# Moving the front of a state-space layer into the feed-forward stage of the sequence before it

**Trace summary.** How to read it: one execution, slowest core, us unless ns; L and a number is a source line. 1 busy time by engine, 2 the same in 40 slices (tenths; PEclk the granted TensorE clock), 3 DMA queues, 4 the chain that set the end, 5 groups by cost and what they waited for, 6 DMA issues and landing times.

```text
span 3930.8 us, 58912 instructions
## 1 busy us (share of the span) xinstructions
PE 3268.8 (83%) x22402; PEld 2239.9 (57%) x22402; DVE 2816.5 (72%) x5072; ACT 2015.3 (51%) x4658; POOL 799.3 (20%) x644
## 2 busy tenths in 40 slices
PE   2558989798898989889788998979889898988877
PEld 1335656566565655656556565655656565565555
DVE  5687687867778686777868778776877868677622
ACT  2346455554645546455554645555464555645432
POOL 1313050310405022040401305031040502204000
PEclk8779999998999989999998999989999899999987
DMA  5112141413314131241313214041321413123110
GB/s 196 62 59 90 47 132 44 140 55 104 104 46 132 44 125 70 73 135 46 113 63 111 84 52 152 20 142 52 112 96 46 132 44 130 65 83 119 46 41 17
DMA packets 205692, 336.50 MB, mean 86 GB/s; under 512 B 23968, under 2 KB 175008, under 8 KB 190688
## 3 DMA queue, kind: packets, MB, share of 16 engines
q1 hardware_dynamic: 205408, 332.72, 24.7%
HBM read 311.66 MB, written 20.97 MB: 85 GB/s over the span
## 4 chain that ended last, share of the span: by engine, by line
PE 51%; DVE 25%; ACT 11%; issue 5%; POOL 3%; SPq 3%; DMA 2%; DVEq 0%; POOLq 0%; ACTq 0%
PE ps L869 8%; DVE region_x L1483 6%; PE ps L638 5%; PE ps L930 4%; PE ps L619 4%; PE ps L815 3%; PE ps L796 3%; POOL region_x L1262 3%; DVE region_x L1463 3%; SPq L330 2%; PE ps L784 2%; PE ps L650 2%; DVE nm L1504 2%; ACT ps L1041 2%; PE ps L829 2%
## 5 line engine op out<-in xcount | busy, mean ns | idle before, releaser
L1262 POOL TENSOR_TENSOR region_x<-region_x 128x512 f32<-128x512 f32 x512 | 645.3, 1275 | 218.5 <-DVE region_x L1483 217.9
L1254 POOL TENSOR_TENSOR region_x<-region_x 128x512 f32<-128x512 f32 x128 | 162.9, 1272 | 2585.8 <-DMA rows_of_dt<-region_x 2506.0
L1041 ACT ACTIVATE ps<-region_x,aneg 128x255 f32<-128x255 f32 x1024 | 444.5, 473 | 407.0 <-DVE region_x L1483 312.5
L1483 DVE TENSOR_TENSOR_SCAN region_x<-ps,region_x 128x512 f32<-128x512 f32 x512 | 614.4, 1213 | 28.4 <-ACT ps L1041 26.6
L1504 DVE TENSOR_REDUCE nm<-ps 128x4 f32<-128x1024 f32 x256 | 306.7, 1218 | 43.5 <-PE ps L619 38.7
L869 PE MATMUL ps<-xTy,wide 128*128 128x256 f32 x1280 | 334.2, 420 | 0.0
L1347 DVE TENSOR_TENSOR xh<-ps,xh 128x512 f32<-128x512 f32 x80 | 55.2, 690 | 368.3 <-PE ps L930 162.2
L1605 DVE TENSOR_REDUCE rmax<-ps 128x4 f32<-128x1024 f32 x128 | 153.7, 1222 | 203.0 <-PE ps L796 201.6
L869 PEld LDWEIGHTS ps<-xTy,wide 128*128 128x128 f32 x1280 | 264.5, 212 | 50.1 <-issue 7.0
L1168 ACT ACTIVATE region_y<-ps,rmax 128x256 f32<-128x256 f32 x512 | 234.9, 482 | 64.9 <-DVE rmax L1605 64.9
L619 PE MATMUL ps<-region_y 64*128 64x256 f32 x1024 | 171.8, 475 | 114.6 <-DVE VP L1590 52.4
(11 more groups left out here) (247 smaller groups left out, 6642.7 us busy)
## 6 DMA issues: line engine op xcount, KB each, us to landing
region_x<-rows_of_dt SPq DMA_DIRECT2D x1024, 128.0 KB, 2.9
wide<-in_wgate SPq DMA_DIRECT2D x16, 1280.0 KB, 5.3
wide<-in_wup SPq DMA_DIRECT2D x16, 1280.0 KB, 8.1
down<-in_wmoe SPq DMA_DIRECT2D x16, 1280.0 KB, 5.6
wide<-in_wq SPq DMA_DIRECT2D x16, 1024.0 KB, 4.9
wide<-in_wk SPq DMA_DIRECT2D x16, 1024.0 KB, 7.8
wide<-in_wv SPq DMA_DIRECT2D x16, 1024.0 KB, 10.0
down<-in_wo SPq DMA_DIRECT2D x16, 1024.0 KB, 8.5
```

The lines of the kernel that those rows point to most:

```text
L1041: last = f(ps[:, 1 + 2 * (k % 2), half * T + 1:(half + 1) * T], dt_rep[k % SLOTS][:, 1:T], ACT.Exp, scale=aneg[:, k, half:half + 1])
L1262: nc.gpsimd.tensor_tensor(hbuf[k % HSLOTS], hbuf[k % HSLOTS], csb, ALU.mult).then_inc(hc_ready, 1)
L1483: nc.vector.tensor_tensor_scan(flat(hbuf[k % HSLOTS]), ps[:, 1 + 2 * (k % 2), :], flat(hbuf[k % HSLOTS]), 0.0, ALU.mult, ALU.add).then_inc ...
```

**Old kernel.**

| what | before |
|---|---|
| median of three runs | 3932.6 us |
| the profiled execution: its time, its span | 3932.63 us, 3930.8 us |
| TensorE matmul busy | 3268.8 us (83%) |
| VectorE busy | 2816.5 us (72%) |
| ScalarE busy | 2015.3 us (51%) |
| Pool busy | 799.3 us (20%) |
| mean granted TensorE clock | 0.924 |
| chain that ended last: TensorE, VectorE, ScalarE, issue | 51%, 25%, 11%, 5% |

**Task.**

```python
xz = x @ W_in                                  # 256 -> 2 * 512
xin, z = split(xz, 2)
xc = silu(causal_depthwise_conv(xin, conv_w, conv_b))     # 4 taps
dt, Bm, Cm = split(xc @ W_xproj, [64, 80])     # low rank, B and C
dt = softplus(dt @ W_dt + b_dt)
# for every step t:  h = exp(dt * A) * h + dt * B * xc ;  y = sum(h * C)   (16 states)
y = (y + xc * Dp) * silu(z)
out = y @ W_out
...
# then, for the same sequence: sparse attention over the context, quantised FFN (256 -> 1024 -> 256),
# and in the second layer: self attention, cross attention, mixture of experts
x = layernorm(x + L0_attn(x)); x = layernorm(x + L0_xattn(x, ctx, itok)); x = layernorm(x + L0_ffn(x))
x = layernorm(x + L1_attn(x)); x = layernorm(x + L1_xattn(x, ctx));       x = layernorm(x + L1_ffn(x))
```

**Change tried.** For every sequence but the first, `conv_products`, `conv_half`, `gates`, `dt_rank`, `softplus_parts` and the low rank run inside `ffn` of the sequence before; the first sequence does them alone ahead of the merged order. The convolution has another form: ScalarE writes four scaled products per tile straight from PSUM (the last tap into `conv`, three into `taps`), and Pool adds the three to `conv`; the copy `xin` and the twelve VectorE instructions are gone. VectorE's softplus work (`dt_half`) is done for half 0 in the FFN and for half 1 in `mamba`. C and B follow the FFN's last matmul. Buffers that must outlive the FFN lie in 5,632 elements from `EARLY` on, PSUM banks of the FFN's second part are other ones, and the `ORDER` lists are new. The diff, cut to its core (removed pieces that come back in the new functions are left out):

```diff
 
 
 ORDER = {
-    "sp": (131, "x9 y1 x1 y1 x1 y2 x16 y1 x6 y1 x38"),
...
+    "sp": (123, "x17 y1 x1 y1 x1 y1 x23 y3 x29"),
+    "pe": (61, "y3 x1 y10 x1 y5 x1 y6 x1 y4 x1 y8 x1 y8 x2 y3 x3 y2 x1 y2 x3 y1 x1 y1 x4 y1 x1 y2 x1 y1 x2 y1 x1 y1 "
+        "x1 y1 x3 y1 x3 y1 x2 y2 x2 y1 x2 y1 x1 y3 x1 y1 x2 y1 x2 y1 x1 y4 x1 y2 x2 y2 x1 y1 x1 y1 x2 y1 x4 "
...
+X_STEPS = 55
+DT_STEPS = 6
+A_STEPS = 5
...
-        RX, RY = 12816, 9216
+        EARLY = 11792
+        RX, RY = EARLY + 5632, 9216
+        xc, zs, conv = in_x(EARLY, (M, T)), in_x(EARLY + 1024, (M, T)), in_x(EARLY + 2048, (M, T))
+        taps = [in_x(EARLY + 3072 + 512 * k, (2, T)) for k in range(TAPS - 1)]
+        yT, csb = in_x(2048, (M, T)), in_x(EARLY + 5120, (2, T))
+        bsb = in_x(1536, (2, T))
+        dtr = in_x(4096, (T,))
+        sp_x, sp_e, sp_l = conv, in_x(EARLY + 3072, (M, T)), in_x(EARLY + 4096, (M, T))
+        sp_u = in_x(0, (M, T))
...
@@ -371,6 +372,8 @@
                         sp.wait_ge(decay_ready, at(i, UNITS, k - SLOTS + 1))
                     spread_rows(i, 0, k, dt_rep[k % SLOTS]).then_inc(rep_dt[k % SLOTS], 16)
                     yield
+                    if k == 4:
+                        sp.wait_ge(cnt_ps, at(i, 4, 4))
...
+            def projected(i, n):
+                for m in (2 * n, 2 * n + 1):
+                    for k in range(KD):
+                        last = mm(bank(n)[:, m % 2, :], W["win"][:, k, m * P:(m + 1) * P],
+                                  xTx[:, k, :], start=(k == 0), stop=(k == KD - 1))
+                last.then_inc(xz, 1)
+
+            def low_rank(i):
+
+                yield
+                for k in range(M):
+                    pe.wait_ge(silu_x, at(i, 2, k // 2 + 1))
+                    last = mm(ps[0:RANK + 2 * NS, 0, 0:T], W["wx"][:, k, :], xc[:, k, :], start=(k == 0), stop=(k == M - 1))
+                last.then_inc(xdbl, 1)
...
+            def c_and_b(i):
+
                 yield
                 pe.wait_ge(silu_z, i + 1)
+                pe.wait_ge(dtr_sb, i + 1)
+                pe.wait_ge(dt_x, at(i, 2, 2))
                 for half in range(2):
-                    last = mm(bank(2)[:, half, :], W["rep"][RANK:RANK + 2 * NS, 2 + half, :],
+                    last = mm(bank(1)[:, half, :], W["rep"][RANK:RANK + 2 * NS, 2 + half, :],
                               dtr[RANK:RANK + 2 * NS, :], start=True, stop=True)
                 last.then_inc(xdbl, 1)
                 yield
-                pe.wait_ge(c_sb, i + 1)
                 for half in range(2):
                     last = mm(bank(2)[:, half, :], W["rep"][RANK:RANK + 2 * NS, half, :],
                               dtr[RANK:RANK + 2 * NS, :], start=True, stop=True)
...
+            def mamba(i):
                 yield from counts_by_key(i)
                 for n in range(UNITS // 4):
                     yield
                     if n == 0:
                         pe.wait_ge(dt_x, at(i, 2, 1))
+                        if i:
+                            pe.wait_ge(X.sum_read, at(i - 1, 3, 3))
                     if n == 4:
                         pe.wait_ge(y_done, at(i, 2, 1))
                     pe.wait_ge(hc_ready, at(i, UNITS, 4 * n + 4))
...
             def ffn(i):
+                more = i + 1 < B
+                for n in range(2):
+                    yield
+                    if more:
+                        if n == 0:
+                            pe.wait_ge(xT_loaded, at(i + 1, 16, 16))
+                            pe.wait_ge(X.sum_read, at(i, 3, 2))
+                        projected(i + 1, n)
...
+                if more:
+                    pe.wait_ge(taps_sb, at(i + 1, 2, 2))
...
@@ -699,29 +698,40 @@
                             last = mm(ps[:, 2 * tt + half, :], qT[:, k, tt * P:(tt + 1) * P],
                                       w1q[:, k, half * 512:(half + 1) * 512], start=(k == 0), stop=(k == KD - 1))
                     last.then_inc(f_h_ps, 1)
-                if i + 1 < B:
+                yield
+                if more:
                     pe.wait_ge(f_h, at(i, TT, 2))
+                    projected(i + 1, 2)
+                    projected(i + 1, 3)
+                    yield from low_rank(i + 1)
+                    pe.wait_ge(silu_z, i + 2)
                     yield from counted(i + 1, 0, 2)
                 else:
-                    yield from [None] * 2
-                for tt in range(TT):
-                    yield
+                    yield from [None] * 6
+                for tt, b in enumerate((3, 2)):
+                    yield
+                    if more and tt == 0:
+                        pe.wait_ge(cnt_sb, at(i + 1, 4, 2))
                     pe.wait_ge(f_q, at(i, 4, tt + 3))
                     for k in range(KF):
-                        last = tr(ps[:, tt, :].bitcast(BF16).rearrange("p (k t) -> p k t", t=P)[:, k, :],
+                        last = tr(ps[:, b, :].bitcast(BF16).rearrange("p (k t) -> p k t", t=P)[:, k, :],
                                   qb[:, tt, k * P:(k + 1) * P], W["identb"][:])
                     last.then_inc(f_qT_ps, 1)
                 for tt in range(TT):
                     yield
+                    if more and tt == 0:
+                        pe.wait_ge(dt_x, at(i + 1, 2, 1))
...
                 last.then_inc(X.sum_ps, 1)
-                if i + 1 < B:
-                    yield from counted(i + 1, 2, 3)
+                if more:
+                    yield from c_and_b(i + 1)
+                    yield from counted(i + 1, 2, 4)
+                    yield from counts_turned(i + 1)
                 else:
-                    yield
+                    yield from [None] * 4
...
@@ -934,6 +944,14 @@
             def all_first():
                 for _ in counted(0, 0, 4):
                     pass
+                pe.wait_ge(xT_loaded, 16)
+                for n in range(3):
+                    projected(0, n)
+                pe.wait_ge(cnt_sb, 4)
+                projected(0, 3)
+                for piece in (low_rank, c_and_b, counts_turned):
+                    for _ in piece(0):
+                        pass
                 for i in range(B):
                     yield from mamba(i)
                     yield from latent(i)
...
-                    f(xin[:, 2 * half:2 * half + 2, TAPS - 1:], bank(half), ACT.Copy)
+            def conv_products(i, half):
+                act.wait_ge(xz, at(i, 4, half + 1))
+                if half:
+                    act.wait_ge(conv_sum, at(i, 6, 3))
+                for j in range(2):
+                    m = 2 * half + j
+                    f(conv[:, m, :], bank(half)[:, j, :], ACT.Identity, bias=W["convb"][:, m:m + 1],
+                      scale=W["convw"][:, m, TAPS - 1:TAPS])
+                    for k in range(TAPS - 1):
+                        late = TAPS - 1 - k
+                        last = f(taps[k][:, j, late:T], bank(half)[:, j, 0:T - late], ACT.Copy,
+                                 scale=W["convw"][:, m, k:k + 1])
+                last.then_inc(taps_sb, 1)
+
+            def gates(i):
                 table(SILU_SET)
                 act.wait_ge(xz, at(i, 4, 4))
                 f(zs, ps[:, 2:4, :].rearrange("p a (b t) -> p (a b) t", t=T), ACT.Silu).then_inc(silu_z, 1)
-                yield
+
+            def conv_half(i, half):
+                table(SILU_SET)
+                act.wait_ge(conv_sum, at(i, 6, 3 * half + 3))
+                f(xc[:, 2 * half:2 * half + 2, :], conv[:, 2 * half:2 * half + 2, :], ACT.Silu).then_inc(silu_x, 1)
+
+            def dt_rank(i):
                 act.wait_ge(xdbl, at(i, 3, 1))
                 f(dtr[0:RANK + 2 * NS, :], ps[0:RANK + 2 * NS, 0, 0:T], ACT.Copy).then_inc(dtr_sb, 1)
...
+
+            def c_copy(i):
+                act.wait_ge(xdbl, at(i, 3, 2))
+                f(csb, bank(1), ACT.Copy).then_inc(c_sb, 1)
                 act.wait_ge(xdbl, at(i, 3, 3))
                 f(bsb, bank(2), ACT.Copy).then_inc(b_sb, 1)
+
+            def softplus_parts(i, half):
+                ms = slice(2 * half, 2 * half + 2)
+                table(EXP_LN)
+                act.wait_ge(dt_ps, at(i, 2, half + 1))
+                for m in (2 * half, 2 * half + 1):
+                    last = f(sp_x[:, m, :], bank(half)[:, m % 2, :], ACT.Identity, bias=W["bdt"][:, m:m + 1])
+                last.then_inc(dt_x, 1)
+                act.wait_ge(dt_x, at(i, 2, half + 1))
+                f(sp_e[:, ms], sp_x[:, ms], ACT.Abs).then_inc(dt_abs, 1)
+                act.wait_ge(dt_abs, at(i, 2, half + 1))
+                f(sp_e[:, ms], sp_e[:, ms], ACT.Exp, scale=-1.0).then_inc(dt_exp, 1)
+                act.wait_ge(dt_exp, at(i, 2, half + 1))
+                f(sp_l[:, ms], sp_e[:, ms], ACT.Ln, bias=onec[:, 0:1]).then_inc(dt_ln, 1)
+
+            def mamba(i, c, before):
+                if i:
+                    rstd_guess_of(X, i - 1, before, 5)
+                    before.close()
-                    if k == 0:
```

(156 more changed lines are left out.)

57 lines of the change are left out of this document (3 added, 54 removed), and 12 rows, old and new, of the table ORDER.

**Forecast.** The prediction took TensorE and VectorE, the two busiest engines, to bound the kernel in turn. Fifteen handovers at 4 us save 60 us, less about 3 us for the first sequence: 57 us, so 3875 us, range 3795 to 3950.

**After the run.** Faster: a run takes 2.7% less time than it did.

| what | before | after |
|---|---|---|
| median of four runs | 3932.84 us (3928.22 to 3936.11) | 3824.81 us (3822.11 to 3828.33) |
| the profiled execution: its time, its span | 3932.63 us, 3930.8 us | 3828.33 us, 3826.5 us |
| TensorE matmul busy | 3268.8 us | 3238.3 us |
| VectorE busy | 2816.5 us | 2824.9 us |
| ScalarE busy | 2015.3 us | 2083.5 us |

The changed kernel takes 0.9725 of the time (95% interval 0.9712 to 0.9739): 108 us less, where 57 us were forecast.

The account below looks back on a forecast made before the run.

Parts of the forecast that it names:

- the head shrinks by more than the FFN grows: Head to FFN: 7.7 us of TensorE in-projection moves; what finds no idle slot lengthens the FFN as the head shortens.
- some 4.9 us of slots: FFN stretch: TensorE idles 4.2 and 0.7 us there, so slots take in some 4.9 of the in-projection's 7.7 us.
- the term of 4 us for each of 15 handovers: Between sequences: each of the 15 handovers gets 4 us shorter, 60 us in all.
- The clock: TensorE's clock, 0.79 in the head and 1.00 in the FFN's first part, was left out of the sum.
- a relief of VectorE: Head of the layer: taking the convolution off VectorE frees 5.3 us of it a sequence.
- The first sequence: Program start: it pays about 3 us more, its convolution being a chain over ScalarE and Pool with nothing beside it.
- strongest way to the other side: FFN has no room: each grows by the head's loss and 3 us more, giving 3978 us; slower had chance 0.21.

**Why the time fell by 108 us where 57 us were forecast.**

The stages of one period are named here as follows: the head runs from the end of one FFN's last matmul to the first scan of the next sequence, then come the scans, the middle (up to the next FFN's first matmul) and the FFN. The front is what must be done before the first scan: in-projection, convolution, low rank, dt and softplus, and the rows that are read back.

**The main cause: the front of the state-space layer no longer stands between two sequences.** With the front moved into the FFN and the convolution left in its old form on VectorE, the kernel took 3771.5 us, 155 us less than the 3926.6 us of the kernel before in the same runs. With the move kept for in-projection and convolution, but low rank, softplus, C and B put back behind the FFN, it took 3962.7 us, and nothing was left of the gain. The front ends with dt's way to HBM and back as replicated rows, and that is off the path too: over the run VectorE's products waited 8.8 us for these rows before, 0.2 us in the changed kernel and 35.9 us with low rank and softplus put back. In the chain that ended last the shares of Pool, the DMA queue and DMA fell from 3%, 3% and 2% to 0%, 0% and 1%. In the changed kernel the first scan comes 23.9 us after the FFN's last matmul, before it came 39.6 us after it; VectorE's last wait ahead of it is now for the tail of the other stream's mixture of experts.

**The new form of the convolution is a loss, not part of the gain.** In the kernel before it made the time 123 us longer (4049.4 for 3926.6 us). In the changed kernel, going back to the old form made it shorter: 0.9613 of the kernel before where the change has 0.9725. Taking 5.8 us of multiply-adds a sequence (12 of 481 ns) off VectorE freed nothing there: VectorE was busy 174.9 us a period before and 175.8 after, since six of its instructions wait for Pool's six additions, 5.9 us together. With these additions cut to almost nothing the kernel took 3749.1 us. They cost more than VectorE's time: TensorE idled 3.30 and 1.68 us ahead of the FFN for VectorE, and the sixteen matmuls behind that took 6.18 us, at a granted clock of 0.59 over that stretch, where they took 3.67 us at 1.00 with the additions cut.

**Where the forecast was right.** It said that the head shrinks by more than the FFN grows, and that the net is the idle time of TensorE that gets filled, some 4.9 us of slots, of which it counted 4 us. Idle time of TensorE fell by 4.6 us (30.7 to 26.1 us) in the period shown, one from the middle of the run. The direction was right, and the time lay in the range. That 4 and 4.6 us lie so close is luck, as the idle time was not filled where the forecast had it.

**Where it missed: the term of 4 us for each of 15 handovers.** It measured 7.97 us on the mean of the fifteen periods (7.6 us on the mean of the thirteen without the first and the last), and three things are in it.

- The slots were sought in the wrong stage. The forecast counted 4.2 + 0.7 us of idle TensorE around the start of the FFN and in it. There it was not filled: the middle and the FFN together had 9.8 us of idle TensorE before and 10.2 us after. TensorE idled most in the scans, 17.8 of 70.1 us, where VectorE was full (67.7 us). The work of the other stream that left the head went there: that stage became 6.5 us longer and its idle time 5.3 us less.
- The clock was left out of the sum. TensorE's busy time for the same matmuls fell by 2.1 us in the period shown, and by 30.5 us over the run (3268.8 to 3238.3 us), 1.9 us a sequence. Some 20 of these 30.5 us are the clock: TensorE was busy for 414.7 us at half clock before and for 374.8 us after, and half of the difference is what the lower level costs. The trace after lacks 48 of 22,402 matmul records, which may be part of the rest. The granted clock of the head was 0.91 before and 0.95 after, that of the FFN 0.90 and 1.00; that of the middle fell from 1.00 to 0.96, behind the waits for Pool.
- The convolution was counted as a relief of VectorE without a price. It cost 225.2 - 221.8 = 3.4 us a period against the old form in the same place. The move alone is worth 231.9 - 221.8 = 10.1 us a period, 2.5 times the term.

**The first sequence: 3 us forecast, 16.0 us measured.** Its first scan starts 6.1 us later (79.5 to 85.6 us), and its own middle and FFN, which now hold the next sequence's front, are 7.0 and 2.9 us longer, with no head of another sequence to save on. With the convolution in its old form that first scan starts at 76.6 us, so the new form costs 9 us there, and with Pool's additions cut at 83.1 us, so 2.5 of the 9 us are these additions. The forecast named the chain and left out that the first sequence also takes on the front of the second. The last period has none to take on and is 14.6 us shorter, 7 us more than the ones before it, which gives part of the 16.0 us back.

**The forecast's strongest way to the other side did not come about as it was put.** It said that the FFN has no room, grows by what the head loses and 3 us more. The FFN grew by 1.7 us from its first matmul on, with eight table loads in a period of the trace where there were six. What is true of it lies ahead of that matmul: the chain of norm and quantisation on VectorE was delayed there by the waits for Pool, and the middle took 89.4 us where it took 82.4 us with the convolution in its old form.

**What stays open.** Moving the front and laying the pieces out anew belong together, since the lists count pieces and another placing needs other lists; what the new lists are worth by themselves was not tried. The run with the low rank put back used the lists made for the other placing, so part of its loss may be theirs and not the latency of the moved pieces: its first scan came 29.1 us after the FFN's last matmul, 10.5 us sooner than in the kernel before, and still its time was 0.9% longer. How the gain divides between the shorter way to the first scan, the replicated rows that are there in time and the slots filled in the scans, no run separates.

**What to carry to other kernels.**

When two streams share the engines in a fixed order, look for the serial chain at the seam between two iterations, and ask in which stage the engine that sets the pace idles: the gain is what goes into those slots, and they can be far from the place of the edit. Price a move from VectorE to Pool by what VectorE does at that very time, not by the busy time taken off it; here 5.8 us taken off came back as 5.9 us of waits, in a chain that mattered. Test the parts of a combined change one by one: one part here was worth 155 us, the other cost about 50 of it.

**What the runs showed of the hardware.**

A VectorE instruction can be held up for most of the length of a Pool instruction. In the changed kernel an addition of 128x128 elements took 1.37 us beside Pool and 0.29 us without it, a multiply-add of 128x2 elements 1.12 and 0.16 us, the same in each of the 15 sequences that have them. Each of Pool's six additions took 1.28 us by its own group and delayed one VectorE instruction by about 1 us; Pool itself was not slower than elsewhere (1.27 us for its products beside the scans). Other kinds of instruction were not touched: in the same trace the statistics of the norm took 0.42 us on the mean, beside Pool as well as without it, and the scans, which read one operand from PSUM and one from SBUF, 1.21 us, with Pool busy for 47.6 of the 76.6 us of their stage.

TensorE's granted clock fell behind idle time: after 3.30 and 1.68 us of idling ahead of the FFN it was 0.59 over 6.2 us, and sixteen matmuls took 6.18 us; after 0.55 and 0.63 us it stayed at 1.00, and they took 3.67 us.

The Trainium skill, page "SBUF — State Buffer", section "Who interferes with whom", states a rule that fits this: VectorE and GpSimd share one pair of SBUF ports, a VectorE instruction with two SBUF inputs, or in a mode that uses both ports, contends with a GpSimd instruction that reads SBUF, the second to come blocks until the first is done, and one with at most one SBUF input outside those modes doesn't contend. The trace agrees for both sides of it: the delayed additions and multiply-adds above read two operands from SBUF, the delayed tensor_scalar (1.17 for 0.23 us) reads one, and statistics and scans ran at their usual 0.42 and 1.21 us. On who comes second it agrees in five of the six: the multiply-add of L1405 starts at 1326.59 us, 0.03 us ahead of Pool's third addition, and is the one that is delayed. Which mode those tensor_scalar instructions ran in, no trace here shows.
